# A vision-tower tokenizer: matmuls on quarters of the array, softmax shares spread through DRAM, pixel sums shared by two engines

## The chip, the cores and the metric

The kernel runs on one core of one Trainium2 chip. Its time is the device time of one execution in microseconds (us). The engines of the core are TensorE (PE), which multiplies matrices into the eight banks of PSUM, VectorE (DVE), ScalarE (ACT), GpSimd (POOL), which here works on SBUF alone, and SyncE (SP), whose queue issues the DMAs.

## The reference, cut to what matters

The whole model is a tokenizer over 64 images, followed by two transformer layers. The change is in the tokenizer alone; the later stages (block attention, routed FFN, holographic attention, a mixture of 16 experts) stay as they are.

```python
# features: 64 images x 64 channels x 64 x 64 pixels, float32; patches of 4 x 4 pixels, 8 heads of 8 channels
x = features.reshape(b, c, h, s, w, s)                       # s = 4, h = w = 16
reduce_feats = x.mean((3, 5))...                             # 256 tokens an image: the mean of each patch
unf = ...reshape(b, c, hw, n).transpose(0, 2, 3, 1)          # n = 16 pixels of each patch
q  = _ln(reduce_feats, ln_q_w, ln_q_b) @ Wq.T                # one query a token
kv = _ln(unf, ln_kv_w, ln_kv_b) @ Wkv.T                      # a key and a value for every pixel
attn   = softmax(einsum('bhpd,bhpnd->bhpn', q * scale, k))   # over the 16 pixels of the patch
aggre  = einsum('bhpn,bhpnd->bhpd', attn, v)
return reduce_feats + aggre @ proj_w.T + proj_b
```

## The kernel before, in words

Two images make a pair: their 64 + 64 channels fill the 128 partitions, and 32 pairs follow one another through a pipeline that is written out by hand, engine by engine, in `tokenizer` (L192). A pair has 4096 pixels a partition (2 MB in all), in 8 chunks of 512. Four buffers hold four pairs of pixels.

Every engine runs its own list of steps; step n works on several pairs. TensorE makes the keys of pair n+1 (`key`, L420) and, behind them, the values of pair n (`value`, L434), and does the statistics of pair n+2 in between (`ahead_of`, L456). Weights are block diagonal (`twice`, L54), so one 128-row matmul of 256 columns (`pixel_mm`, L252) handles both images at once, and half of the array multiplies by zeros. Float32 matmuls show as two passes (records) each. The layer norm of the pixels is folded: centred weights, and the variance of each pixel from `mean_mm`, `var_mm` (L383, L392), whose 32-column results go to four column groups of one PSUM bank, as those of `score_mm` do (L404).

VectorE multiplies keys by queries (L621), makes the softmax of pair n+1 between the value chunks of pair n (`softmax`, L647), multiplies values by their softmax weights (L634) and sums 16 pixels to one (`reduce`, L624). ScalarE squares the pixels (L521), takes exponentials and reciprocal roots, and normalizes the query (L555 to L569). GpSimd adds the 16 pixels of each patch in four halvings (`pool_pair`, L323).

A softmax share belongs to a head and a pixel, and it must reach the 8 channels of that head. For that the share is split into three bfloat16 parts (`hi`, `mid`, `lo`: L671, L673, L526, L350, L356), twelve small DMAs stack the parts (L297), TensorE multiplies the stack by a matrix of ones (`tok_stack`, `tok_spread`), and ScalarE copies the result out of PSUM (`tok_wide`, L548).

PSUM banks: keys 2 and 3, values 0 and 1, the spread shares 6 and 7, variance 4, scores 5; the query shares bank 3, the mean bank 2 and the projection bank 0. So TensorE makes chunk c of the keys when VectorE has used chunk c-2, and likewise for values.

SP's queue, in order: the twelve stack DMAs of a pair, then the reload of a pixel buffer whose values are all made (L300).

## Time and profile before

| | before |
|---|---|
| median of 3 runs | 2534.39 us (2531.97 to 2535.96) |
| profiled execution | 2535.57 us, its span 2533.4 us |
| busy over the span | PE 88%, DVE 72%, ACT 60%, POOL 18% |
| mean granted TensorE clock | 0.948 of full speed |
| the tokenizer's last instruction ends | 867.1 us from the start of the span |

Times within the trace are counted from the start of the span. A busy TensorE is not TensorE at its peak, since matmuls are pipelined and a record holds the fill and the drain too: of two 128x256 passes in a row, the second starts some 0.22 us after the first although each record is 0.38 us long. The granted clock is the share of TensorE's 2.4 GHz that was given; 0.5 is the lower of its two levels, 1.2 GHz.

### The profile page before, as it was taken

The page shows a single profiled execution, that of the slowest core. Times are in us where ns is not written, and L with a number is a line of the kernel's source. Part 1 is how long each engine was busy: PE and PEld are TensorE (multiplying, and loading weights), DVE is VectorE, ACT ScalarE, POOL GpSimd, SP SyncE. Part 2 cuts the span into 40 slices and gives each one's busy share as a digit, 9 for nine tenths or more (in the row PEclk, how much of TensorE's full clock was granted, in tenths as well). Part 3 has the DMA queues.
Part 4 walks back from the last instruction along what each step waited for, and adds up shares of the span by engine and source line. Part 5 has one row for each costly group of instructions (what it writes and reads, how often), then busy time and mean ns, then how long its engine had stood idle before and what let it go on. Part 6 is the DMA issues. An engine that isn't in the chain of part 4 may idle for free. (4 is left out here: it accounts for less than half of the span.)

```text
span 2533.4 us, 34980 instructions
## 1 busy us (share of the span) xinstructions
PE 2221.0 (88%) x10812; PEld 1175.7 (46%) x10812; DVE 1819.8 (72%) x3849; ACT 1523.0 (60%) x2714; POOL 455.7 (18%) x311
## 2 busy tenths in 40 slices
PE   6999999999999788888777777887869999999997
PEld 3555555555555456565444445554522323322232
DVE  3888888788888555555699947567567777777776
ACT  4665656565666367777577755665635555555553
POOL 4454544444454000000000010010000000000000
PEclk9999999999999888998799978998879999999998
DMA  4232232323231000000000010000000000000000
GB/s 187 80 100 99 89 108 84 113 82 114 81 116 47 13 1 1 0 0 0 1 1 0 0 25 1 0 0 0 0 1 1 9 8 4 8 4 8 8 5 13
DMA packets 44945, 89.32 MB, mean 35 GB/s; under 512 B 26192, under 2 KB 40528, under 8 KB 40528
## 3 DMA queue, kind: packets, MB, share of 16 engines
q1 hardware_dynamic: 44880, 88.52, 10.4%
q8 instruction: 33, 0.54, 0.1%
q14 instruction: 32, 0.26, 0.0%
HBM read 71.71 MB, written 4.19 MB: 30 GB/s over the span
## 5 line engine op out<-in xcount | busy, mean ns | idle before, releaser
L1882 DVE SCALAR_TENSOR_TENSOR mo_hid<-psum,mo_nb,mo_gbs 128x1024 f32<-128x1024 f32 x256 | 328.2, 1282 | 138.3 <-ACT mo_gbs L1751 97.6
L1751 ACT ACTIVATE mo_gbs<-psum 128x1024 f32<-128x1024 f32 x256 | 261.0, 1020 | 226.2 <-PE psum L1654 226.2
L1669 PE MATMUL psum<-mo_hid,mo_w2c 128*64 128x512 f32 x1024 | 276.1, 618 | 7.5 <-DVE mo_hid L1882 5.3
L548 ACT ACTIVATE tok_wide<-psum 128x512 f32<-128x512 f32 x256 | 152.6, 596 | 211.6 <-PE psum L250 208.2
L250 PE MATMUL psum<-tok_x,tok_wkc 128*128 128x256 f32 x1024 | 263.1, 392 | 17.9 <-ACT tok_qs L569 17.1
L250 PE MATMUL psum<-tok_x,tok_wvc 128*128 128x256 f32 x1024 | 265.4, 381 | 0.6 <-DVE tok_zp L634 0.6
L1663 PE MATMUL psum<-mo_hs,mo_stage 64*128 64x512 f32 x1024 | 264.1, 594 | 0.3 <-DVE mo_dsel L1937 0.3
L634 DVE TENSOR_TENSOR tok_zp<-psum,tok_wide 128x512 f32<-128x512 f32 x256 | 175.3, 685 | 118.1 <-PE psum L250 117.7
L250 PEld LDWEIGHTS psum<-tok_x,tok_wkc 128*128 128x128 f32 x1024 | 181.4, 189 | 85.1 <-ACT tok_qs L569 30.0
L250 PEld LDWEIGHTS psum<-tok_x,tok_wvc 128*128 128x128 f32 x1024 | 196.6, 192 | 39.1 <-DVE tok_zp L634 2.1
L1403 POOL TENSOR_TENSOR ho_mr<-ho_vps,ho_tab 128x256 f32<-128x256 f32 x32 | 23.2, 726 | 945.0 <-ACT ho_vps L1352 944.9
L621 DVE TENSOR_TENSOR tok_kq<-psum,tok_qs 128x512 f32<-128x512 f32 x256 | 173.4, 687 | 21.3 <-PE psum L250 15.5
L628 DVE TENSOR_REDUCE tok_z<-tok_zp 128x32 f32<-128x512 f32 x256 | 170.3, 675 | 0.0
L331 POOL TENSOR_TENSOR tok_half<-tok_x 128x2048 f32<-128x2048 f32 x32 | 145.9, 4558 | 18.1 <-DMA tok_x<-x 17.9
L1669 PEld LDWEIGHTS psum<-mo_hid,mo_w2c 128*64 128x64 f32 x1024 | 50.6, 134 | 199.7 <-DVE mo_hid L1882 145.6
L1809 POOL TENSOR_TENSOR mo_ya<-mo_ya,weights_sb 128x512 f32<-128x512 f32 x16 | 20.5, 1284 | 637.6 <-DVE mo_ya L1897 637.6
L521 ACT ACTIVATE tok_sq<-tok_x 128x1024 f32<-128x1024 f32 x128 | 124.2, 1041 | 3.9 <-DMA tok_x<-x 3.9
L1654 PE MATMUL psum<-mo_gts,mo_sel 48*128 48x512 bf16 x512 | 100.3, 388 | 10.3 <-ACT mo_gbs L1751 7.4
L1654 PEld LDWEIGHTS psum<-mo_gts,mo_sel 48*128 48x128 bf16 x512 | 24.6, 93 | 177.6 <-ACT mo_gbs L1751 136.8
L250 PE MATMUL psum<-tok_kq,consts_sb 128*32 128x512 f32 (+2 forms) x580 | 92.3, 585 | 15.4 <-DVE tok_spread L608 11.7
L1663 PEld LDWEIGHTS psum<-mo_hs,mo_stage 64*128 64x128 f32 x1024 | 99.9, 193 | 7.1 <-DVE mo_dsel L1937 0.8
L250 PE MATMUL psum<-tok_stack,tok_spread 96*128 96x512 bf16 x256 | 99.3, 388 | 3.4 <-DMA tok_stack<-tok_part 3.4
(299 smaller groups left out, 4292.3 us busy)
## 6 DMA issues: line engine op xcount, KB each, us to landing
tok_x<-x SPq DMA_DIRECT2D x32, 2048.0 KB, 7.6
tok_stack<-tok_part SPq DMA_DIRECT2D x384, 32.0 KB, 1.9
out<-mo_yb SPq DMA_DIRECT2D x64, 64.0 KB, 1.6
weights_sb<-weights_in SPq DMA_DIRECT2D x1, 1789.0 KB, 9.2
consts_sb<-consts SPq DMA_DIRECT2D x1, 1170.0 KB, 5.3
mo_stage<-experts_up SPq DMA_DIRECT2D x2, 512.0 KB, 6.3
mo_wdown<-experts_down SPq DMA_DIRECT2D x1, 512.0 KB, 8.7
```

The source lines that it names most:

```text
L250: return nc.tensor.matmul(out, lhsT, rhs, start=start, stop=stop, **kw)
L331: nc.gpsimd.tensor_tensor(h, v[:, :, 0:2], v[:, :, 2:4], ALU.add).then_inc(S["half"], 1)
L521: A(sq[:, c * CH:(c + 2) * CH], xt[:, at:at + 2 * CH], ACT.Square).then_inc(S["sq"], 1)
L548: A(wide[:, (c % 3) * CH:(c % 3 + 1) * CH], ps[:, WIDE[c % 2], :], ACT.Copy).then_inc(S["wide"], 1)
L621: V.tensor_tensor(patches(kq[:, c * CH:(c + 1) * CH]), patches(ps[:, KEY[c % 2], :]), over_pixels(qs[:, at:at + CP], CP), ALU.mult).then_i ...
L628: V.tensor_reduce(z[:, c * CP:(c + 1) * CP], patches(zp[:, (c % 3) * CH:(c % 3 + 1) * CH]), AX.X, ALU.add).then_inc(S["zred"], 1)
L634: V.tensor_tensor(zp[:, (c % 3) * CH:(c % 3 + 1) * CH], ps[:, VALUE[c % 2], :], wide[:, (c % 3) * CH:(c % 3 + 1) * CH], ALU.mult).then_inc ...
L1654: m = mm(ps[:, GB + img, :], sel[lo:lo + PARTS * NE, P * e:P * e + P], gts[s][lo:lo + PARTS * NE, :], start=True, stop=True)
L1663: m = mm(ps[:, HID + 2 * (e % 2) + img, :], stage[lo:lo + 64, FF * e:FF * e + FF], hs[s][lo:lo + 64, :], start=True, stop=True)
L1669: m = mm(ps[64 * img:64 * img + 64, Y, :], w2c[:, C * e:C * e + C], hid[e % 2][:, UT * img:UT * img + UT], start=False, stop=(e == NE - 1))
L1751: A(images(gbs[e % 2]), ps[:, GB:GB + 2, :], ACT.Copy).then_inc(S["gbs"], 1)
L1882: V.scalar_tensor_tensor(images(hid[e % 2]), ps[:, at:at + 2, :], nb1[:, e:e + 1], images(gbs[e % 2]), ALU.max, ALU.mult)\
```

## The change

Five things, all in the tokenizer:

1. Keys and values are made by 64x64 matmuls on the four quarters of the array (`quarter_mm`), one image a matmul; the value weights are taken crossed, so that image 0's values come out in partitions 64 to 127 and image 1's in 0 to 63. In one turn j of a step (`keys_and_values`) a chunk of keys of a later pair (pair n+2, and one chunk of n+1) and a chunk of values of pair n are made together. The projection's weights (`crossed`) and the order of the softmax rows take the crossing back.
2. Shares stay float32. VectorE writes them once, SP writes them to a DRAM scratch (`put_shares`), and eight DMAs read them back with each row repeated for 8 partitions, straight into `tok_wide` (`spread_shares`). The three parts, the stack, its matmuls and ScalarE's copies are gone.
3. GpSimd adds the upper 8 pixels of each patch of weighted values to the lower 8 (`add_pixels`); VectorE sums the 8 that are left.
4. Statistics run three pairs ahead instead of two (`AHEAD`), pixel loads and the pooling come in halves, and the query, mean and projection get PSUM banks 6 and 7.
5. The order of every engine's list is new.

```diff
-LAG = 5
+AHEAD = 3
+SHIFT = 1
...
+    KEY, VALUE = (2, 3), (0, 1)
+    VAR, SCORE, QUERY, MEAN = 4, 5, 6, 7
+    PROJ = QUERY
...
+    def keyed(n, s, j):
+        return (n + 2, (s + 2) % NX, j - SHIFT) if j >= SHIFT else (n + 1, (s + 1) % NX, NCH + j - SHIFT)
...
     def _(sp):
+        def put_shares(m, s):
+            sp.wait_ge(S["share"], m + 1)
+            for c in range(NCH):
+                sp.wait_ge(wide_in[c], past(m * 16 - 16))
+            sp.dma_start(shared[s % 2], share[:, :]).then_inc(put, 16)
+        def spread_shares(m, s, c):
+            row = 32 * (c % NG) + 16 * (c // NG)
+            if c == 0:
+                sp.wait_ge(put, m * 16 + 16)
+            sp.wait_ge(S["zmul"], past(m * NCH - NCH + c + 1))
+            sp.dma_start(wide[:, c * CH:(c + 1) * CH],
+                         shared[s % 2, row:row + 16, :].unsqueeze(1).broadcast_to([16, HD, CH])).then_inc(wide_in[c], 16)
...
+        def step(n, i, s):
+            more = there(n) and (not isinstance(n, int) or n + NX < NP)
+            if more:
+                sp.wait_ge(S["vx"], n * NCH + 4)
+                load(s, 0, i * NX + (NX + s))
+            if there(n + 1):
+                put_shares(n + 1, (s + 1) % NX)
+                for c in range(NCH):
+                    spread_shares(n + 1, (s + 1) % NX, c)
+            if more:
+                sp.wait_ge(S["vx"], n * NCH + NCH)
+                load(s, 1, i * NX + (NX + s))
...
     def _(pool):
+        def add_pixels(n, c):
+            v = patches(zp[:, (c % 4) * CH:(c % 4 + 1) * CH])
+            k = c % 4
+            pool.wait_ge(S["zmul"], n * NCH + c + 1)
+            pool.wait_ge(S["zred"], past(n * NCH + c - 3))
+            G.tensor_tensor(eighths(zh[:, k * (CH // 2):(k + 1) * (CH // 2)]), v[:, :, 0:PX // 2], v[:, :, PX // 2:PX], ALU.add)\
+             .then_inc(S["zadd"], 1)
...
+        def step(n, i, s):           # GpSimd; a = n + AHEAD
+            for j in range(NCH):
+                if j == 0 and there(a):
...
+                    first_rows(a, sa, 0)
+                if j == 1 and there(a):
+                    pool_rest(a, sa, 0)
+                if j == 2 and there(a):
+                    pool.wait_ge(x_in[sa][1], loads)
+                    first_rows(a, sa, 1)
+                if j == 3 and there(n + 1):
+                    weights_of(n + 1, (s + 1) % NX)
+                if j == 4 and there(a):
+                    pool_rest(a, sa, 1)
+                if there(n):
+                    add_pixels(n, j)
...
     def _(pe):
+        def quarter_mm(bank, w, slot, c, k, img, crossed):
+            n = STRIDE * IMG
+            at = slot * PIX + c * CH + k * n
+            lo = 64 * img
+            o = 64 - lo if crossed else lo
+            v = xt[lo:lo + 64, at:at + n].rearrange("p (i w j) -> p w i j", i=STRIDE, w=SIDE, j=STRIDE)
+            return mm(ps[o:o + 64, bank, k * n:(k + 1) * n], w[lo:lo + 64, lo:lo + 64], v)
+        def keys_and_values(n, s, j):
+            m, ms, c = keyed(n, s, j)
...
+            if has_key:
+                pe.wait_ge(S["kq"], past(m * NCH + c - 1))
+            if has_value:
+                pe.wait_ge(S["zmul"], past(n * NCH + j - 1)).then_inc(S["free"], 1)
+            for k in range(CH // (STRIDE * IMG)):
...
+                    for img in range(2):
+                        last = quarter_mm(KEY[c % 2], wkc, ms, c, k, img, False)
...
+                    for img in range(2):
+                        last = quarter_mm(VALUE[j % 2], wvc, s, j, k, img, True)
...
+        def step(n, i, s):           # TensorE; a = n + AHEAD
+            for j in range(NCH):
+                keys_and_values(n, s, j)
+                if j == 0 and there(a):
+                    mean_mm(a, sa, 0, loads)
+                if j == SHIFT and there(n + 1):
+                    score_mm(n + 1, 1)
...
+                if j == 7 and there(a):
+                    pe.wait_ge(S["qa"], a + 1)
+                    mm(ps[:, QUERY, TOK:2 * TOK], W("tok_wq"), qa[:, :]).then_inc(S["qq"], 1)
...
     def _(dve):
         def reduce(n, c):
-            dve.wait_ge(S["zmul"], n * NCH + c + 1)
+            dve.wait_ge(S["zadd"], n * NCH + c + 1)
...
-            V.tensor_reduce(z[:, c * CP:(c + 1) * CP], patches(zp[:, (c % 3) * CH:(c % 3 + 1) * CH]), AX.X, ALU.add).then_inc(S["zred"], 1)
+            V.tensor_reduce(z[:, c * CP:(c + 1) * CP], eighths(zh[:, k * (CH // 2):(k + 1) * (CH // 2)]), AX.X, ALU.add).then_inc(S["zred"], 1)
...
+        def step(n, i, s):           # VectorE; a = n + AHEAD
+            for j in range(NCH):
+                m, ms, c = keyed(n, s, j)
+                if there(m):
+                    key(m, ms, c)
+                if there(n):
+                    value(n, j)
+                    if j > 1:
+                        reduce(n, j - 2)
+                if j == 1 and there(n + 1):
+                    normed_scores(n + 1, (s + 1) % NX)
+                if j == 2:
+                    if there(n + 1):
+                        shifted(n + 1)
+                    if there(n - 1):
+                        token(n - 1, i, s - 1)
+                if j == 4 and there(n + 1):
+                    denominator(n + 1)
+                    shares(n + 1)
+            if there(a):
+                query_norm(a)
+            if there(n):
+                reduce(n, NCH - 2)
+            if there(a):
+                variance(a, sa)
+            if there(n):
+                reduce(n, NCH - 1)
```

In TensorE's step the turns left out are: j = 2, the projection of pair n-1 and the first half of the variance of pair a = n+3; j = 3, the second half of its mean; j = 5, the first half of the scores of pair n+2 and the centred query of pair a, which needs all of its pooled tokens; j = 6, the variance of that query and the second half of the pixels' variance. Steps run from n = -3 to 31, so that the first three only fill the pipeline. ScalarE's new list in a step: squares of the first half of pair n+3, the base of pair n, the exponential of pair n+1, squares of the second half, mean squared, query square, query root, the reciprocal root of pair n+2, and last the query of pair n+3 (L566 and L569 of before).

## Rows read from the trace of the kernel before

**Rows 1.** Window of one pair: PE, PEld, DVE, ACT, POOL busy, clock, DMA.

```profile
309.40:335.10 25.70, 25.03 (x130) 14.30 (x129) 20.77 (x36) 15.99 (x25) 12.11 (x7) 1.00 0.29 97
```

**Rows 2.** The line of the reload: duration ns min/median/max, first and last start.

```profile
L303 SPq DMA_DIRECT2D tok_x<-x x28: 336/361/1227, 83.3 to 778.1; - x28
```

**Rows 3.** Waits of VectorE, 75 to 830 us (total, times, longest).

```profile
DVE tok_zp L634 <- PE psum L250: 104.9, 145, 1.6
```

**Rows 4.** Groups by line, TensorE, 0 to 880 us (busy, mean ns, idle before).

```profile
L250 PE MATMUL psum<-tok_x,tok_wvc 128*128 128x256 f32 x1024 | 265.4, 381 | 0.6 <-DVE tok_zp L634 0.6
...
L250 PE MATMUL psum<-tok_stack,tok_spread 96*128 96x512 bf16 x256 | 99.3, 388 | 3.4 <-DMA tok_stack<-tok_part 3.4
```

**Rows 5.** Timeline of TensorE around 305 us (start, duration).

```profile
304.55 1.07 PE L250 MATMUL psum<-tok_sq,consts_sb 128*32 128x512 f32 x8
305.55 0.39 PE L250 MATMUL psum<-tok_stack,tok_spread 96*128 96x512 bf16 x1
305.77 1.03 PE L250 MATMUL psum<-tok_x,tok_wvc 128*128 128x256 f32 x4
```

**Rows 6.** Groups by line, TensorE, the last stage: half arrays.

```profile
L1669 PE MATMUL psum<-mo_hid,mo_w2c 128*64 128x512 f32 x1024 | 276.1, 618 | 7.5 <-DVE mo_hid L1882 5.3
...
L1663 PE MATMUL psum<-mo_hs,mo_stage 64*128 64x512 f32 x1024 | 264.1, 594 | 0.3 <-DVE mo_dsel L1937 0.3
```

**Rows 7.** Groups by line, the other engines, 0 to 880 us.

```profile
L628 DVE TENSOR_REDUCE tok_z<-tok_zp 128x32 f32<-128x512 f32 x256 | 170.3, 675 | 0.0
...
L334 POOL TENSOR_TENSOR tok_quarter<-tok_half 128x1024 f32<-128x1024 f32 x32 | 75.4, 2355 | 2.5
...
L350 POOL TENSOR_TENSOR tok_attn<-tok_attn,tok_part 128x512 f32<-128x512 f32 x32 | 37.0, 1156 | 95.2 <-DVE tok_attn L673 95.2
...
L690 DVE TENSOR_TENSOR tok_rstd<-psum,tok_mean 128x256 f32<-128x256 f32 x64 | 23.8, 414 | 0.0
...
L673 DVE TENSOR_TENSOR tok_attn<-tok_attn,tok_rden 128x512 f32<-128x512 f32 x32 | 22.1, 692 | 1.1
...
L341 POOL TENSOR_TENSOR tok_pooled<-tok_half 128x256 f32<-128x256 f32 x32 | 19.6, 612 | 2.5
L566 ACT ACTIVATE tok_kq<-tok_kq,weights_sb,tok_small 128x256 f32<-128x256 f32 x32 | 19.5, 608 | 0.0
...
L1004 DVE TENSOR_REDUCE at_kss<-at_ksq 128x4 f32<-128x256 f32 x2 | 0.8, 417 | 3.8 <-ACT at_ksq L950 3.8
```

**Rows 8.** Timeline of VectorE and GpSimd around 1562 us.

```profile
1561.65 1.04 DVE L1451 SCALAR_TENSOR_TENSOR ho_uk<-ho_tk,consts_sb 128x256 f32<-128x256 f32 x1
1561.69 0.73 POOL L1404 TENSOR_TENSOR ho_mi<-ho_vps,ho_tab 128x256 f32<-128x256 f32 x1
...
1562.62 0.47 DVE L1453 SCALAR_TENSOR_TENSOR ho_uq<-ho_tq,consts_sb 128x256 f32<-128x256 f32 x1
```

**Rows 9.** Timeline of TensorE in the attention stage: an idle stretch.

```profile
934.19 1.13 PE L787 MATMUL psum<-at_o,consts_sb 128*128 128x256 f32 x4 [2.87 <-DVE at_o L1042]
```

**Rows 10.** Windows of the attention stage: a stretch behind it, and the stage.

```profile
935.80:939.20 3.40, 3.40 (x16) 2.38 (x14) 2.48 (x6) 3.07 (x5) 0.00 (x0) 0.51 0.00 0
900.00:1220.00 320.00, 268.27 (x1350) 190.21 (x1349) 184.71 (x471) 232.89 (x560) 0.00 (x0) 0.94 0.00 0
```

**Rows 11.** DMA issues: count, KB each, median us to landing.

```profile
tok_x<-x SPq DMA_DIRECT2D x32, 2048.0 KB, 7.6
tok_stack<-tok_part SPq DMA_DIRECT2D x384, 32.0 KB, 1.9
out<-mo_yb SPq DMA_DIRECT2D x64, 64.0 KB, 1.6
...
mo_stage<-experts_up SPq DMA_DIRECT2D x2, 512.0 KB, 6.3
```

**Rows 12.** Timelines: the first pair's query, and the tokenizer's last instruction.

```profile
34.09 0.38 ACT L569 ACTIVATE tok_qs<-psum 128x256 f32<-128x256 f32 x1 [1.05 <-PE psum L250]
...
866.65 0.42 DVE L644 TENSOR_TENSOR tokens<-psum,tok_base 128x256 f32<-128x256 f32 x1 [0.79 <-PE psum L250]
```

More of the change, by code:

```diff
@@ L86, in shape_constants @@
                 head_sel[lo:lo + HD, a, row] = 1.0
-                for part in range(PARTS):
-                    spread[32 * part + row, a, lo:lo + HD] = 1.0
     k.add("var_sel", var_sel.reshape(P, -1))
@@ L199, in tokenizer @@
     NG = 4
+    HALF = PIX // 2
     def sb(name, cols, dt=F32):
@@ L224, in tokenizer @@
     rden = sb("tok_rden", CP)
[L225 to L229 removed]
+    share = sb("tok_share", CH)
+    wide = sb("tok_wide", NCH * CH)
+    zp = sb("tok_zp", 4 * CH)
+    zh = sb("tok_zh", 4 * CH // 2)
     z = sb("tok_z", TOK)
```

524 lines of the change are left out of this document (196 added, 328 removed).

## The prediction

> **What bounds the kernel now.** I read the windows first. In the tokenizer a pair takes 25.7 us, of which TensorE is busy 25.0, VectorE 20.8, ScalarE 16.0, GpSimd 12.1, at full clock [rows 1]. The reloads confirm the period: 27 intervals between 83.3 and 778.1 us, 25.73 us each [rows 2]. Then the waits: VectorE's main wait, 105 us in 145 pieces, is for TensorE's values [rows 3]. So TensorE sets the pace and VectorE, 5 us a pair below it, is next. Any change that only lightens TensorE is worth at most the distance to VectorE's own chain, and that chain is what I add up.
>
> **The change, part by part.**
>
> *Quarters on TensorE.* A chunk of values costs four passes of 256 columns, 1.03 us with the drain [rows 5], 0.26 us of busy time a pass over all 1024 [rows 4]; the keys cost the same. No row shows 64x64 tiles. The nearest rows are two column halves and two row halves: 276.1/1024 = 0.27 and 264.1/1024 = 0.26 us a 512-column pass, the same as a 256-column pass of the full array, so both kinds of halves run side by side [rows 4, 6]. The four column strips of the variance do too: 8 passes of 512 columns take 1.00 us until the next start [rows 5]. From above, quarters that don't overlap at all would cost 16 passes x 0.22 = 3.5 us a turn j; from below 0.87. I take full overlap, because both kinds of halves show it: key and value chunk together in some 0.95 us, 1.1 until VectorE can start. Removed are also eight spread matmuls (99.3/32 = 3.1 us of busy time [rows 4]). Left for a pair: 8 x 0.95 + 6 x 1.0 (mean, variance, scores) + 2.1 for four small products = 15.7 us.
>
> The Trainium skill (page "TensorEngine Tiling (Array Packing)", section "Gotcha 1: PSUM Pressure") says that row tiles can't use one PSUM bank at the same time. Here the quarters of image 0 and image 1 have different rows and one bank, in different partitions; the row halves of [rows 6] write two banks, so the trace doesn't decide it. By that rule the turn costs two at a time; what this makes of the time is the first rival.
>
> *VectorE.* Its 20.77 us lose half of eight sums of 512 (0.675 to the 0.417 of a 256-element sum: 2.06 us) and one normalization (0.69) [rows 1, 7]: 18.0 us. This is now the longest engine, and everything is behind it in order. The waits I add by walking one step:
> - End of the step: the query's normalization comes after chunk 7, ScalarE's 0.61 us [rows 7] follows, then TensorE's query product (0.5), and only then the first key and value chunk of the next step (1.1): 2.4 us with hand-overs. VectorE meanwhile has two half sums and the variance, 0.83 + 23.8/32 = 1.6 us [rows 7]. Stall 0.85.
> - Turn 1: TensorE puts four means (1.0) between chunk 0 and chunk 1, VectorE has only 1.3 us of key and value to cover 2.0. Stall 0.7.
> - Dependent pairs without cover (scores to maximum, sum to reciprocal to share): 0.5 together.
> In the other turns VectorE has 1.7 to 3.4 us against 0.95 to 2.5 of TensorE; no stall. This far the step is 20.1 us. The walk itself, in us from VectorE's start: key and value 1.3 a turn, a half sum 0.4, other operations 0.7 each. VectorE ends turns 0 to 7 at 1.3, 4.7 (scores, maximum), 7.4 (shift, token), 9.1, 12.6 (denominator, share), 14.2, 15.9 and 17.8, the query's normalization at 18.2 and the rest at 19.7. TensorE has the chunks of turns 1 to 7 ready at 2.0, 4.0, 6.5, 8.5, 9.9, 13.6 and 16.1; the sixth waits for the centred query, which needs GpSimd's pooled tokens at 12. The next chunk 0 is ready at 20.5.
>
> *GpSimd against VectorE.* GpSimd drops two 1.16 us operations and takes eight adds of 256 at 0.61: 12.1 - 2.3 + 4.9, and some 0.6 for pooling in halves, makes 15.3 us [rows 1, 7], below VectorE; its adds follow the value by two turns, which cover them. But one row is a warning: a VectorE operation with two SBUF inputs took 1.04 us beside a GpSimd operation that began with it, and 0.47 alone [rows 8]; it waited for GpSimd. The new step has two such operations, the shifted scores in turn 2 and the share in turn 4. In the walk the shifted scores come 0.8 to 1.5 us before GpSimd ends its 2.36 us first halving (L334's size, [rows 7]), the share may meet a shorter one. Bounds: 0 (they miss each other) and 2.4 + 1.0 us; I take 1.2 a pair.
>
> *TensorE's clock.* It is 1.00 in the tokenizer now [rows 1]. In the new step TensorE has nothing between its last chunk and the query product, about 3 us. The attention stage has such a stretch, 2.87 us waiting for VectorE [rows 9]; behind it 3.4 us ran at a granted 0.51, the 1.2 GHz level, and the whole stage averages 0.94 [rows 10]. The half-speed stretch would fall on the start of the next step, where VectorE waits for TensorE: up to 1.7 us if each step has it, 0 if none. I take 0.9.
>
> *The shares' way.* ScalarE loses eight copies and a conversion, off the path: it is idle 9.7 of 25.7 us already [rows 1]. The constants shrink by 128 KB, which I leave uncounted, 0.4 us at the rate below. The new way is put (256 KB to DRAM) and eight reads of 256 KB. Nothing in the trace repeats rows out of DRAM. A small DMA lands after 1.6 to 1.9 us, and 2 MB after 7.6, so a MB costs (7.6 - 1.9)/2 = 2.85 us and 256 KB 0.7 [rows 11]. From above, 512 KB in small packets landed after 6.3 us, 2.2 us per 256 KB if each moved alone [rows 11]. I take 0.7, the reading nearest in size of row. Then the put, issued at the share (12.6 us into the step), has landed at 15, the first chunk at 18, the eighth near 23; the first is needed at 21. Behind them on SP's queue is the second half of a pixel load, issued once the value of chunk 7 is made, landed about 5 us into the next step, where GpSimd (4.9) and the mean of turn 3 (6.3) want it. So the DMAs are just hidden, and this is the thinnest cover of the change. Each 0.1 us more a read moves that load by 0.8.
>
> *Start and end.* The first query is ready at 34.5 us now [rows 12]; half loads bring it to some 32. Two filling steps of 15 us follow, so the first full step begins near 62. 29 full steps, then three without statistics, keys and softmax in turn: 19 + 14 + 12 = 45 us.
>
> **Sum.** Period 18.0 + 0.85 + 0.7 + 0.5 + 1.2 + 0.9 = 22.2, with rounding of the walk 22.3. The tokenizer ends at 62 + 29 x 22.3 + 45 = 754 us instead of 867.1 [rows 12]: 113 less. Against the profiled execution of 2535.57 that is 2422; the median of the runs is 1.2 lower, so 2421. The later stages keep their code and their time.
>
> **The rivals.**
>
> *Quarters two at a time.* If the two images exclude each other, a turn costs 1.75 instead of 0.95. TensorE's list from the first chunk to the last is then 19.8 us, and the end of the step (VectorE 2.1, ScalarE 0.7, query 0.5, first chunk 1.75) brings 25.0; VectorE's lock is hidden, the clock adds 0.9: 25.9. 64 + 29 x 25.9 + 46 = 861: 2529, no change. For it: the unshown bank case above. Against it: column strips share a bank without loss [rows 5], and here the images' columns differ too. 0.13.
>
> *Neither lock nor clock costs.* Period 20.1 to 20.4: 62 + 29 x 20.2 + 44 = 692, and 2360. For it: the stage with such pauses still averages 0.94 [rows 10], and GpSimd may be ahead of the scores. Against it: [rows 8 to 10]. 0.18.
>
> *The reads of the shares bind.* This is the one on the other side. The eight reads stand in one queue in front of the second half of each pixel load. Beyond some 0.95 us a read, that load comes too late for GpSimd's halving and the mean, TensorE stops in turn 3 with the next chunk behind it, and VectorE with it; every step then waits for its own DMAs. At 1.33 us a read the period is 26 and nothing is gained; at 1.6 it is 28.3: 62 + 29 x 28.3 + 46 = 929, and 2597. For it: 2.2 is not excluded, each row is read eight times over. Against it: a MB in 2.85 us, and a DMA share of 0.29 now. 0.13.
>
> **How the numbers follow.** My forecast, between 2385 and 2480 by itself (period 21.2 to 24.4), has 0.56. The range of 2345 to 2535 adds the two rivals without the slow one and leaves out about 0.15. A difference of 0.2% is what a measurement of this kernel can tell from none. Faster: 0.56 + 0.18, two thirds of the quarters' rival (its time is spread around 2529) and a small part of the reads' rival, 0.84; same 0.04; slower 0.12.
>
> **What would show it.** Reloads some 22.3 us apart. Quarter matmuls of a turn within 1.1 us: if 1.75, the first rival. VectorE busy near 18 of a period, and its waits for TensorE at the first two chunks of a step. The shifted scores (shaped as L660) longer than 0.68 us, with a GpSimd operation ending under them: if they stay at 0.68, no lock. Granted clock in the tokenizer near 0.94. Waits for `tok_wide` or, at GpSimd, for the pixel loads: if these are above 1 us a pair, the reads bind. The prediction is wrong if the period lies outside 21.2 to 24.4, and its mechanism is wrong if VectorE's longest wait is for a DMA or for GpSimd.

## The result, and the profile after

| | before | after |
|---|---|---|
| median | 2534.22 us | 2487.50 us (2485.76 to 2490.15) |
| ratio to before | | 0.9817, interval 0.9800 to 0.9834 |
| profiled execution, its span | 2535.57, 2533.4 | 2488.81, 2486.7 |
| mean granted clock | 0.948 | 0.919 |
| tokenizer ends | 867.1 | 818.8 |
| the stages behind it | 1666.3 | 1667.9 |

The change makes the kernel 1.8% faster, 46.7 us, where 113 were forecast. All of it is in the tokenizer. In its own parts: the first full step starts at 66.6 us (62 forecast), 29 steps take 709.9 us or 24.48 each on the mean (22.3 forecast, 647 us), and what follows takes 42.3 (45). The 63 us that are missing are in the steps, 2.2 us in each on the mean. (A step is counted from VectorE's first key to that of the next step.)

Windows of the kernel after, columns as in [rows 1]: a step, and the stretch at its end.

```profile
412.10:415.50 3.40, 3.13 (x22) 1.37 (x26) 0.89 (x3) 2.01 (x4) 2.03 (x1) 0.52 1.06 262
...
391.64:415.54 23.90, 18.23 (x188) 6.78 (x184) 18.78 (x34) 10.86 (x16) 16.92 (x17) 0.93 0.63 186
```

TensorE fell from 25.0 us to 18.2, VectorE from 20.8 to 18.8, GpSimd rose from 12.1 to 16.9 [rows 1]. No engine fills the step any more, and TensorE runs 3.4 us of it at the 1.2 GHz level (0.52), as behind the pause in [rows 10].

Timeline of TensorE after: the passes of one turn.

```profile
405.96 0.43 PE L254 MATMUL psum<-tok_x,tok_wkc 64*64 64x256 f32 x2
405.97 0.43 PE L254 MATMUL psum<-tok_x,tok_wvc 64*64 64x256 f32 x2
406.22 0.38 PE L254 MATMUL psum<-tok_x,tok_wkc 64*64 64x256 f32 x2
...
406.65 0.38 PE L254 MATMUL psum<-tok_x,tok_wkc 64*64 64x256 f32 x2
406.67 0.38 PE L254 MATMUL psum<-tok_x,tok_wvc 64*64 64x256 f32 x2
```

Four quarters start together (each row holds two of them), the next four some 0.22 to 0.27 us later, much as one full pass does in [rows 5]: keys and values of a chunk take 0.95 us or so, as forecast. The Trainium skill's rule cited ahead ("TensorEngine Tiling (Array Packing)", "Gotcha 1: PSUM Pressure") would have them two at a time; here two row tiles with different columns share a bank at the same time, so the trace disagrees, and its rival falls.

Waits of VectorE after, 75 to 830 us (total, times, longest), as [rows 3].

```profile
DVE tok_kq L609 <- PE psum L254: 174.0, 119, 4.0
```

Waits of TensorE after, the whole trace.

```profile
PE psum L254 <- ACT tok_qsq L564: 80.9, 31, 2.7
PE psum L254 <- POOL tok_pooled L356: 74.8, 31, 4.9
```

VectorE waits for TensorE more than before (105 us), and TensorE waits 2.6 us a pair for the query's end and 2.4 for GpSimd's pooled tokens. The first of the two pauses stands in the prediction (about 3 us at the end of the step); the wait for the pooled tokens has no term in the sum.

Groups by line after (busy, mean ns | idle before), as [rows 7].

```profile
L364 POOL TENSOR_TENSOR tok_zh<-tok_zp 128x256 f32<-128x256 f32 x256 | 194.2, 760 | 222.4 <-DVE tok_zp L623 222.4
...
L617 DVE TENSOR_REDUCE tok_z<-tok_zh 128x32 f32<-128x256 f32 x256 | 104.4, 409 | 0.5 <-POOL tok_zh L364 0.5
...
L645 DVE TENSOR_TENSOR tok_score<-tok_score,tok_top 128x512 f32<-128x512 f32 x32 | 43.4, 1356 | 0.0
...
L658 DVE TENSOR_TENSOR tok_share<-tok_attn,tok_rden 128x512 f32<-128x512 f32 x32 | 24.2, 755 | 5.5 <-DVE tok_rden L652 4.7
```

DMA issues after, as [rows 11].

```profile
tok_x<-x SPq DMA_DIRECT2D x64, 1024.0 KB, 5.2
tok_wide<-tok_shared SPq DMA_DIRECT2D x256, 256.0 KB, 4.8
```

The half sums are as forecast. The shifted scores take 1.36 us instead of 0.68, so the lock of [rows 8] is there; GpSimd's additions take 0.76, not 0.61. The shares land in time: VectorE waited 2.4 us in all for them. The pixel load that stands behind their reads on SP's queue does not always; this is shown below.

Timeline of all engines after, the middle and the end of the step whose first key starts at 391.56 (start, duration, idle before).

```profile
396.85 2.37 POOL L341 TENSOR_TENSOR tok_half<-tok_x 128x1024 f32<-128x1024 f32 x1
397.63 2.14 DVE L645 TENSOR_TENSOR tok_score<-tok_score,tok_top 128x512 f32<-128x512 f32 x1
399.17 1.18 POOL L364 TENSOR_TENSOR tok_zh<-tok_zp 128x256 f32<-128x256 f32 x1
...
400.51 1.28 POOL L372 TENSOR_TENSOR tok_attn<-tok_score,tok_rstd 128x512 f32<-128x512 f32 x1 [0.15 <-ACT tok_score L532]
...
402.43 1.29 POOL L349 TENSOR_TENSOR tok_quarter<-tok_half 128x512 f32<-128x512 f32 x1
...
404.49 0.79 POOL L356 TENSOR_TENSOR tok_pooled<-tok_half 128x128 f32<-128x128 f32 x1
405.33 0.70 PE L254 MATMUL psum<-tok_pooled,consts_sb 128*128 128x256 f32 x2 [1.79 <-POOL tok_pooled L356]
...
409.73 0.69 DVE L609 TENSOR_TENSOR tok_kq<-psum,tok_qs 128x512 f32<-128x512 f32 x1 [1.03 <-PE psum L254]
...
411.71 0.60 ACT L564 ACTIVATE tok_qsq<-tok_qr,weights_sb,tok_small 128x256 f32<-128x256 f32 x1 [2.21 <-DVE tok_qr L599]
412.37 1.22 PE L254 MATMUL psum<-tok_qsq,weights_sb 128*128 128x256 f32 x2 [2.67 <-ACT tok_qsq L564]
413.52 0.69 PE L254 MATMUL psum<-tok_x,tok_wkc 64*64 64x256 f32 x2
```

Read it downwards. GpSimd's first additions (397 to 399) hold VectorE's shift, the shift then holds GpSimd's next addition (1.18 us), and the pooled tokens are done 13.7 us into the step (405.28), where the walk has them at 12. TensorE has waited 1.8 us for them with the chunk of turn 6 behind the wait, turn 7 is 2 us late against the walk (409.73), and after the second pause the query product takes 1.22 us and not 0.70, the passes of the next first chunk 0.69 and not 0.43: half clock.

The steps are not all alike. In 8 of the 29, GpSimd waited 0.9 to 2.7 us for the second half of the coming pair's pixels; these steps take 24.9 to 28.4 us, and most of those behind them some 22.9. The others take about 23.9. GpSimd's waits for pixels in the whole trace (the longest is the first load), and the timeline of a long step, first key at 189.42:

```profile
POOL tok_half L341 <- DMA tok_x<-x: 28.0, 10, 14.9
```

```profile
197.03 2.38 POOL L341 TENSOR_TENSOR tok_half<-tok_x 128x1024 f32<-128x1024 f32 x1 [2.35 <-DMA tok_x<-x]
...
204.95 1.22 PE L254 MATMUL psum<-tok_pooled,consts_sb 128*128 128x256 f32 x2 [4.00 <-POOL tok_pooled L356]
...
206.11 0.69 PE L254 MATMUL psum<-tok_x,tok_wkc 64*64 64x256 f32 x2
```

Here TensorE's wait for the tokens is 4.0 us instead of 1.8 (3.8 to 4.0 in all eight), and behind it too the passes run at half clock (0.69).

Where a step loses its time on the mean shows best in the starts of VectorE's turns, counted from the step's first key, mean of steps 2 to 28 of each trace (the walk without lock and clock in the first line):

| | turn 1 | 2 | 3 | 4 | 5 | 6 | 7 | query norm | next step |
|---|---|---|---|---|---|---|---|---|---|
| walk | 2.0 | 4.7 | 7.4 | 9.1 | 12.6 | 14.2 | 16.1 | 17.8 | 20.5 |
| after | 2.49 | 5.02 | 8.13 | 9.80 | 13.24 | 16.36 | 19.26 | 20.79 | 24.50 |
| query product later | 1.23 | 3.75 | 7.00 | 9.50 | 13.02 | 16.78 | 19.98 | 21.51 | 23.16 |
| centred query later | 2.67 | 5.19 | 8.09 | 10.19 | 13.58 | 15.11 | 17.29 | 18.84 | 22.71 |
| wide fill | 2.03 | 4.56 | 8.11 | 9.72 | 13.11 | 16.60 | 19.76 | 21.30 | 24.17 |
| scores in PSUM | 2.47 | 5.01 | 7.46 | 9.15 | 12.69 | 15.79 | 18.99 | 20.52 | 23.86 |
| both later | 1.42 | 3.95 | 6.40 | 13.37 | 16.96 | 18.48 | 20.02 | 21.54 | 23.18 |
| and pixels earlier | 1.67 | 4.20 | 6.99 | 9.62 | 13.05 | 14.57 | 17.27 | 18.84 | 20.49 |

When turn 5 starts, the changed kernel is 0.6 us behind the walk; it loses 1.5 more until turn 6 starts, 1.0 until turn 7 and 1.0 at the end.

### The profile page after: what moved, and what is told of

Read it like the earlier page. It is cut to its first block and busy times, and to the rows that moved or that the text cites. A ratio compares the mean times of both kernels' runs of the same rounds, so it can differ in the third digit from the quotient of the medians.

```text
span 2486.7 us, 39176 instructions
## 1 busy us (share of the span) xinstructions
PE 2024.7 (81%) x12588; PEld 944.7 (38%) x12604; DVE 1736.4 (70%) x3816; ACT 1360.5 (55%) x2426; POOL 604.3 (24%) x631
## 3 DMA queue, kind: packets, MB, share of 16 engines
q1 hardware_dynamic: 72528, 151.30, 20.5%
## 5 line engine op out<-in xcount | busy, mean ns | idle before, releaser
L254 PE MATMUL psum<-tok_x,tok_wkc 64*64 64x256 f32 x2048 | 303.8, 421 | 19.5 <-DVE tok_zp L623 18.8
L254 PE MATMUL psum<-tok_x,tok_wvc 64*64 64x256 f32 x2048 | 303.4, 421 | 5.6 <-DVE tok_zp L623 5.6
L1381 POOL TENSOR_TENSOR ho_mr<-ho_vps,ho_tab 128x256 f32<-128x256 f32 x32 | 23.2, 726 | 927.0 <-ACT ho_vps L1330 926.9
L364 POOL TENSOR_TENSOR tok_zh<-tok_zp 128x256 f32<-128x256 f32 x256 | 194.2, 760 | 222.4 <-DVE tok_zp L623 222.4
L254 PEld LDWEIGHTS psum<-tok_x,tok_wkc 64*64 64x64 f32 x2048 | 134.8, 143 | 242.5 <-issue 209.0
L1787 POOL TENSOR_TENSOR mo_ya<-mo_ya,weights_sb 128x512 f32<-128x512 f32 x16 | 20.5, 1284 | 638.6 <-DVE mo_ya L1875 638.6
L341 POOL TENSOR_TENSOR tok_half<-tok_x 128x1024 f32<-128x1024 f32 x64 | 152.6, 2385 | 29.2 <-DMA tok_x<-x 28.0
L254 PEld LDWEIGHTS psum<-tok_x,tok_wvc 64*64 64x64 f32 x2048 | 133.0, 143 | 12.8 <-issue 10.8
L532 ACT ACTIVATE tok_score<-tok_score 128x512 f32<-128x512 f32 x32 | 20.2, 630 | 176.6 <-DVE tok_score L645 176.6
L617 DVE TENSOR_REDUCE tok_z<-tok_zh 128x32 f32<-128x256 f32 x256 | 104.4, 409 | 0.5 <-POOL tok_zh L364 0.5
L254 PE MATMUL psum<-tok_qsq,weights_sb 128*128 128x256 f32 x64 | 31.8, 590 | 80.9 <-ACT tok_qsq L564 80.9
```

The source lines that it names most:

```text
L254: return nc.tensor.matmul(out, lhsT, rhs, start=start, stop=stop, **kw)
L341: G.tensor_tensor(o, v[:, :, 0:2], v[:, :, 2:4], ALU.add).then_inc(S["half"], 1)
L364: G.tensor_tensor(eighths(zh[:, k * (CH // 2):(k + 1) * (CH // 2)]), v[:, :, 0:PX // 2], v[:, :, PX // 2:PX], ALU.add)\
L617: V.tensor_reduce(z[:, c * CP:(c + 1) * CP], eighths(zh[:, k * (CH // 2):(k + 1) * (CH // 2)]), AX.X, ALU.add).then_inc(S["zred"], 1)
```

## The experiments

Three theories for the 2.2 us: **clock** (the pause before the query product and the half-speed stretch behind it), **pooled** (GpSimd's chain, and TensorE's wait with the sixth chunk behind it), **lock** (VectorE and GpSimd blocking each other). All ratios are to the kernel before.

**The query product later.**

```diff
+                if j == 0 and there(n + 2):          # behind the means of turn 0
+                    pe.wait_ge(S["qa"], n + 3)
+                    mm(ps[:, QUERY, TOK:2 * TOK], W("tok_wq"), qa[:, :]).then_inc(S["qq"], 1)
...
-                if j == 7 and there(a):
-                    pe.wait_ge(S["qa"], a + 1)
-                    mm(ps[:, QUERY, TOK:2 * TOK], W("tok_wq"), qa[:, :]).then_inc(S["qq"], 1)
```

> The step of the changed kernel takes 24.47 us on the mean where 22.3 were forecast. Here the query product leaves the end of TensorE's step and stands behind the pixel means in the first turn of the next step; nothing else moves. Theory clock (TensorE idles before this product until the query's norm and copy are done, falls to half speed in nearly every step, and the next step's first chunk is built at half speed): the pause goes, the stretch from the last turn's end to the next step's start falls from 3.7 to about 1.6 us, the granted clock goes from 0.92 to 0.98 or more, the step to about 22.3 us, the kernel to about 2426 us. Theory pooled (GpSimd's pooled tokens hold TensorE ahead of the sixth chunk, and that sets the step): the late turns 6 and 7 stay as they are and the gain is at most 0.5 us a step, about 2475. Theory lock (VectorE and GpSimd block each other): nothing changes, 2485 to 2490.

Measured: 2453.92 us, 0.9676 (0.9660 to 0.9692), 34 us less than the changed kernel. The end of the step went from 3.7 to 1.65 us, as the clock theory said. But turns 6 and 7 came later, and the clock rose to 0.925 only: TensorE, now earlier, waited longer for the pooled tokens. Its waits in that kernel:

```profile
PE psum L254 <- POOL tok_pooled L356: 89.8, 31, 5.2
...
PE psum L254 <- ACT tok_qsq L564: 24.5, 29, 1.8
```

The tokens were 75 us and the query's end 81 in the changed kernel. Both numbers of the clock theory, 0.98 and 2426, are missed.

**The centred query later.**

```diff
                 if j == 5:
...
-                    if there(a):
-                        pe.wait_ge(S["pooled"], 2 * a + 2)
...
-                        mm(ps[:, QUERY, 0:TOK], K("centre"), pooled[:, sa * TOK:(sa + 1) * TOK]).then_inc(S["qc"], 1)
                 if j == 6 and there(a):
-                    pe.wait_ge(S["qsq"], a + 1)
-                    mm(ps[:, QUERY, TOK:2 * TOK], K("mean"), qsq[:, :]).then_inc(S["qv"], 1)
                     var_mm(a, 1)
+                    pe.wait_ge(S["pooled"], 2 * a + 2)
...
+                    mm(ps[:, QUERY, 0:TOK], K("centre"), pooled[:, sa * TOK:(sa + 1) * TOK]).then_inc(S["qc"], 1)
+                if j == 7 and there(a):
+                    pe.wait_ge(S["qsq"], a + 1)
+                    mm(ps[:, QUERY, TOK:2 * TOK], K("mean"), qsq[:, :]).then_inc(S["qv"], 1)
```

> The centred query, for which TensorE waits for the pooled tokens, goes from before to behind the sixth chunk's keys and values, and the product of its squares one turn later. Theory pooled: turn 6 starts at about 14.3 us of a step and not at 16.4, turn 7 follows, the query's own norm comes later by at most 0.5, and the step loses about 2 us: 2428. Theory clock: the query's chain ends later by what is moved, so the pause before the query product does not shrink; at most 0.5 us a step, about 2475, or slower by up to 15. Theory lock: no change.

Measured: 2440.68 us, 0.9618 (0.9596 to 0.9641), 47 us less, 13 short of the pooled theory's number. Turn 6 starts at 15.1, 1.3 us earlier, turn 7 at 17.3, 2.0 earlier, and the query's norm with it. A step is 1.8 us shorter: this one wait carries most of the 2.2 that were missing in it.

**Filling the pause.** Two sizes of the same idea:

```diff
                 if j == 7 and there(a):
+                    pe.wait_ge(S["mean2"], a + 1)
+                    for _ in range(5):                # the second version: range(2), 512 columns of xt
+                        mm(ps[:, MEAN, 0:TOK], K("centre"), K("ones"))
                     pe.wait_ge(S["qa"], a + 1)
```

> Five extra products of the mean matrix's size, into a bank that is free there, stand in TensorE's pause before the query product; no wait changes. So the clock alone is tried. Theory clock: the half-speed stretch at the start of each step goes, the query product takes 0.70 us and not 1.22, the first chunk's passes a quarter of a microsecond and not half, the granted clock goes to about 0.97, and 0.9 to 1.4 us a step are won: about 2450. Theories pooled and lock: 2485 to 2500, the extra products cost nothing or a little.

Measured: 2532.15 us, 0.9983 (0.9973 to 0.9994), 45 us more than the changed kernel, in no theory's range. Its timeline of TensorE shows pauses that no engine releases:

```profile
688.93 0.70 PE L254 MATMUL psum<-tok_qsq,weights_sb 128*128 128x256 f32 x2 [0.31 <-ACT tok_qsq L567]
695.58 0.69 PE L254 MATMUL psum<-tok_x,tok_wkc 64*64 64x256 f32 x2 [5.95 <-issue]
```

Its page has more on the instruction queue (packets, MB, share):

```profile
q8 instruction: 85, 1.39, 0.2%
```

The changed kernel has 39 packets there. The five long pauses stand four steps apart, at the turn of the loop that holds four steps, each with a shorter one behind it; code loading is a reading that fits, and the version with fewer instructions tests it; no row names the cause of these pauses. Without these steps and the ones behind them, steps 2 to 28 take 24.55 us on the mean.

> The clock once more, by fewer instructions: two extra products of 512 columns stand in TensorE's pause before the query product, where five of 256 columns cost 45 us, most of it in pauses of up to 6 us at the turn of the loop over four steps, in which the instruction queue loaded 85 packets and not 39. If the half-speed stretch at the start of a step is a loss by itself: 0.7 to 1.4 us a step, 2450 to 2470. If the stretch only moves to the step's other pause, that for the pooled tokens, as the steps of the first fill without such a loop turn show (24.55 us on the mean, 24.47 in the changed kernel): 2480 to 2495. If the code still does not fit: 2505 or more, with pauses that have no releaser.

Measured: 2476.58 us, 0.9768 (0.9751 to 0.9784), 11 us less, with 39 packets again. The first chunk now runs at full clock in every step (the end of the step 2.87 instead of 3.71, turn 1 at 2.03 instead of 2.49), so the half clock costs 1.3 us a step there. But a step gains only 0.3, for the stretch has moved. Timeline of TensorE, one step:

```profile
490.96 0.70 PE L254 MATMUL psum<-tok_pooled,consts_sb 128*128 128x256 f32 x2 [4.01 <-POOL tok_pooled L356]
491.59 0.69 PE L254 MATMUL psum<-tok_x,tok_wkc 64*64 64x256 f32 x2
...
499.57 0.70 PE L254 MATMUL psum<-tok_qsq,weights_sb 128*128 128x256 f32 x2 [0.76 <-ACT tok_qsq L567]
500.20 0.43 PE L254 MATMUL psum<-tok_x,tok_wkc 64*64 64x256 f32 x2
```

Behind the query product (499.57) the passes now take 0.43; behind the wait for the pooled tokens, 4.0 us in this step, they take 0.69. The number lies between the ranges of the two theories.

**The scores in PSUM.**

```diff
-                pe.wait_ge(S["s1"], m)                # TensorE, ahead of the next scores
+                pe.wait_ge(S["shifted"], m)
...
-            V.tensor_tensor(score[:, :], ps[:, SCORE, :], rstd[...], ALU.mult).then_inc(S["s1"], 1)
+            V.tensor_tensor(ps[:, SCORE, :], ps[:, SCORE, :], rstd[...], ALU.mult).then_inc(S["s1"], 1)
...
-            V.tensor_tensor(patches(score[:, :]), patches(score[:, :]), over_pixels(top...
+            V.tensor_tensor(patches(score[:, :]), patches(ps[:, SCORE, :]), over_pixels(top...
```

> The normed scores of a pair stay in PSUM, and the shift reads them there, so that the instruction of VectorE that waits most often for GpSimd (1.36 us on the mean, 0.68 in the kernel before) has one input in SBUF where it had two. Theory lock: it takes 0.7 to 0.8 us again, GpSimd's additions and its tree of pixels are blocked less too, and the step loses 0.7 to 1.0 us: about 2461. Theories clock and pooled: the shift is shorter but the step ends where it did, 2480 to 2490; and if the reads from PSUM cost more than those from SBUF, slower by up to 10.

Measured: 2472.47 us, 0.9746 (0.9730 to 0.9763), 15 us less, a step 0.6 us shorter; the lock theory had forecast 0.7 to 1.0 and 2461, the two others 2480 to 2490, so the number lies between them. The tile's row (durations min/median/max) shows the shift free of GpSimd:

```profile
L645 DVE TENSOR_TENSOR tok_score<-psum,tok_top x32: 676/680/683, 52.8 to 781.4; 128x512 f32<-128x512 f32 x32
```

The Trainium skill ("SBUF — State Buffer", "Who interferes with whom") says that a VectorE instruction with two SBUF inputs contends with a GpSimd instruction that reads SBUF, that one with at most one SBUF input (outside VectorE's two-port modes) does not, and that the order of issue decides who is blocked. The traces agree: the shift took up to 2.47 us with two SBUF inputs and at most 0.68 with one, and in the step shown above it waited for the addition that began before it (396.85) and then held the one that came after (399.17).

**The pixel sums back on VectorE.**

```diff
-                if there(n):
-                    add_pixels(n, j)
...
-            V.tensor_reduce(z[...], eighths(zh[...]), AX.X, ALU.add).then_inc(S["zred"], 1)
+            V.tensor_reduce(z[...], patches(zp[...]), AX.X, ALU.add).then_inc(S["zred"], 1)
```

> One part of the change is undone: VectorE sums all 16 pixels of a patch of the weighted values, and GpSimd's eight additions of a pair are gone. VectorE has about 2.1 us a step more (the wide sum 0.67 and not 0.41), GpSimd 6 us less. Theory pooled: GpSimd has its pooled tokens in time, the wait of TensorE for them (75 us over the kernel) goes, turns 6 and 7 are back by 2.5 us, VectorE's longer turns give 1 to 2 us of it up: 2440 to 2475. Theory lock: fewer blocks on both engines, in the same direction. Theory clock: the pause at the end of the step stays, turns are longer: 2500 to 2545. The forecast's own sum, in which VectorE is the bound: plus 2.1 us a step, about 2548.

Measured: 2526.64 us, 0.9977 (0.9967 to 0.9987), 39 us more, inside the clock theory's range and below the forecast's own sum. The pooled theory's number is missed, though TensorE's wait for the tokens fell from 75 to 30 us; its wait for the query's end rose from 81 to 113. VectorE lost more than the sums, since GpSimd's halvings now meet the share (groups by line):

```profile
L656 DVE TENSOR_TENSOR tok_share<-tok_attn,tok_rden 128x512 f32<-128x512 f32 x32 | 63.7, 1989 | 5.5 <-DVE tok_rden L650 4.7
```

2.1 us of sums and 1.2 of lock (1.99 against 0.755) go on top of VectorE's step.

**The full array.**

```diff
-                    for img in range(2):
-                        last = quarter_mm(KEY[c % 2], wkc, ms, c, k, img, False)
+                    last = whole_mm(KEY[c % 2], wkc, ms, c, k)      # 128 rows, 256 columns; values likewise
```

> The other part is undone: keys and values of a chunk by passes over all 128 rows, as many columns each, and the rest (shares from the scratch, GpSimd's additions) stays. The values stay in the order of the quarters, so they meet the other image's shares; the time is what counts. If the quarters carry the gain: TensorE needs 32 passes of 0.216 us more a step, 7 us, it has no pauses left, the clock is back near 1.00, a step takes 25.5 to 26.5 us and the kernel 2515 to 2545. If the gain comes from elsewhere (the columns that were stacked for the shares, the shorter sums): 2480 to 2500.

Measured: 2547.07 us, 1.0057 (1.0041 to 1.0074), a step 26.5 us. The quarters are worth 60 us, and without them the rest of the change is a small loss. The length is 2 us above the first range (2515 to 2545), the step at its upper end; the clock is not as forecast (0.934 and not near 1.00): TensorE still pauses for the query, 2.2 us a step.

**Both products later, and the scores in PSUM on top.** The edits of above together.

> Both of TensorE's two long waits of a step are moved behind work that is ready: the query product into the next step's first turn, and the centred query behind the sixth chunk. Alone the first gave 34 us and the second 47. If pause and late pooled tokens are two losses that add: about 2407. If each pause also brings its own half-speed stretch, which only moved to the other wait when one of them was taken away, then more than the sum: the step to 19.8 to 20.5 us, the clock to 0.97 or more, 2365 to 2385. If one loss has two names (the query's chain as a whole bounds the step): about 2435, no better than the second alone.

> Both moves, and the normed scores kept in PSUM, which alone gave 15 us. If the lock is a loss of its own: 13 to 20 us below the kernel with both moves. If the shortened turn only leaves TensorE or the pooled tokens as the bound: within 5 us of it.

Measured: 2440.29 us, 0.9622 (0.9593 to 0.9651), and 2433.30 us, 0.9610 (0.9586 to 0.9634). The two gains don't add: both later is no faster than the centred query alone. That is the number of the third theory, one loss with two names, but the trace shows another bound. The scores on top make no difference that the intervals show. TensorE's largest wait in the kernel with both later is a new one:

```profile
PE psum L254 <- DMA tok_x<-x: 106.6, 28, 6.1
```

Its timeline, all engines, one round of that wait:

```profile
435.01 4.70 SPq L294 DMA_DIRECT2D tok_x<-x  x2
...
442.79 1.46 PE L254 MATMUL psum<-tok_x,consts_sb 128*32 128x512 f32 x8 [3.66 <-DMA tok_x<-x]
442.81 2.37 POOL L341 TENSOR_TENSOR tok_half<-tok_x 128x1024 f32<-128x1024 f32 x1 [4.27 <-DMA tok_x<-x]
...
445.82 1.26 POOL L372 TENSOR_TENSOR tok_attn<-tok_score,tok_rstd 128x512 f32<-128x512 f32 x1
446.19 0.69 DVE L609 TENSOR_TENSOR tok_kq<-psum,tok_qs 128x512 f32<-128x512 f32 x1 [5.12 <-PE psum L254]
...
448.99 0.69 DVE L658 TENSOR_TENSOR tok_share<-tok_attn,tok_rden 128x512 f32<-128x512 f32 x1 [0.20 <-DVE tok_rden L652]
...
450.06 0.33 SPq L301 DMA_DIRECT2D tok_shared<-tok_share  x1
...
452.19 5.03 SPq L309 DMA_DIRECT2D tok_wide<-tok_shared  x8
...
457.46 0.38 SPq L294 DMA_DIRECT2D tok_x<-x  x1
```

This is a loop: the load of the pixels' second half (435.0), 7.8 us later TensorE's means (442.8), behind them the keys for which VectorE waits 5.1 us (446.2), at the end of that turn 4 the share, then put, eight spreads, and behind these on SP's queue the next load (457.5). This round takes 22.45 us, a step of this kernel 23.2 on the mean. GpSimd's additions and weights wait for the same load, but the weights are done at 447.1 and the share starts at 449.0, right behind VectorE's own turn: they are no link of it. The two waits that were moved away had hidden most of this loop.

**Cutting the loop**, on top of both later: the load between the fourth and the fifth spread; GpSimd's weights ahead of its additions; both; both with the scores in PSUM.

```diff
-                for c in range(NCH):
+                for c in range(4):
                     spread_shares(n + 1, (s + 1) % NX, c)
             if more:
                 sp.wait_ge(S["vx"], n * NCH + NCH)
                 load(s, 1, i * NX + (NX + s))
+            if there(n + 1):
+                for c in range(4, NCH):
+                    spread_shares(n + 1, (s + 1) % NX, c)
```

```diff
+                if j == 2 and there(n + 1):
+                    weights_of(n + 1, (s + 1) % NX)
-                if j == 2 and there(a):
+                if j == 3 and there(a):
                     pool.wait_ge(x_in[sa][1], loads)
                     first_rows(a, sa, 1)
-                if j == 3 and there(n + 1):
-                    weights_of(n + 1, (s + 1) % NX)
```

> On top of both late products (2440 us, no better than the centred query alone): the load of the second half of a coming pair's pixels, which SP issued behind all eight spreads of the shares, stands between the fourth and the fifth. Theory loop: in the kernel with both moves the step is a loop through SP's queue. A half issued at 435.0 landed at 442.8 and held TensorE (3.7 us) and GpSimd (4.3 us); GpSimd's weights of the shares stand behind that half's additions, the shares behind those, the put at 450.1 behind the shares, the eight spreads behind the put, and the next half at 457.5 behind them: 22.45 us, the step's length. Four spreads of 0.63 us and their 1 MB go from ahead of the load: landing 4 to 5 us earlier, the step at what the engines need, 20.5 to 21.5 us, 2370 to 2400. Rival rate: the transfers as such are too slow (a half takes 7.5 us and not 5.2), wherever they stand: 2430 to 2445.

> On top of both late products, SP's order as it was: GpSimd makes the weights of the coming pair's shares ahead of its first additions of the second half of the pixels, and not behind them. Theory loop: cut at another place, for the shares no longer wait for the pixels; the put comes 4 to 6 us earlier, the last spread then waits for the seventh value of VectorE and the load follows it at the end of a step: 2375 to 2405. Rival rate: 2430 to 2445. A rival of its own: GpSimd waits for the exponentials with the additions behind it, and its pooled tokens come later than before: slower than 2440 by up to 20.

> Both cuts of the loop together, on top of both late products. Theory loop: once it is cut, the second cut gives little: 2365 to 2395, within 10 us of the better one alone; TensorE's waits are under 1 us each, the clock 0.96 or more. Rival rate: 2425 to 2445.

> The same with the normed scores kept in PSUM. The shift alone was worth 15 us on the changed kernel and 7 on the one with both moves, where the loop took what it gave. Theory loop and lock: with the loop cut it is worth 10 to 20 us again, 2350 to 2380. If TensorE's own work bounds the step by then: within 5 us of the kernel without it.

Measured: 2368.81 us, 0.9351 (0.9328 to 0.9373); 2429.84, 0.9583 (0.9567 to 0.9599); 2384.10, 0.9405 (0.9389 to 0.9421); 2380.87, 0.9398 (0.9371 to 0.9424). The load's place alone brings 71 us, to just under its forecast, and the theory that the transfers are too slow wherever they stand falls. In that kernel the load goes out in the middle of the spreads and TensorE waits 1.3 us instead of 3.7 (timeline):

```profile
435.91 1.07 PE L254 MATMUL psum<-tok_x,consts_sb 128*32 128x512 f32 x8 [1.32 <-DMA tok_x<-x]
...
444.00 2.44 SPq L309 DMA_DIRECT2D tok_wide<-tok_shared  x4
...
447.23 0.34 SPq L294 DMA_DIRECT2D tok_x<-x  x1
447.68 3.03 SPq L309 DMA_DIRECT2D tok_wide<-tok_shared  x4
```

The weights' place missed its forecast (2430 is the number of the refuted rival): it did not cut the loop, which goes through TensorE's list. In that trace TensorE stands 3.6 us for the pixels (until 474.95) with the keys of turn 4 behind it, VectorE's share, at the end of turn 4, starts 6.3 us after that (481.26), and the loads are 22.55 us apart (467.12 and 489.67). With both cuts the time is inside its range, but 15 us above that of the load's move alone where 10 at most were forecast, the clock is 0.93 and not 0.96, and TensorE still waits up to 3.9 us; why the weights ahead cost 15 us there was not tried further. The scores on top of both cuts bring 3 us, within the 5 of the second theory.

**What is left.** Four last questions: the load's move alone on the changed kernel, the scores in PSUM on the best kernel, and the load two spreads earlier (the wide fill, above, was the fourth).

> The changed kernel with the one move of SP's queue alone. If the loop through SP's queue comes up only once the two late products are gone from its way: no gain, 2480 to 2495, for in the changed kernel GpSimd waited 28 us in all for these pixels and TensorE none. If it set the step there already, under the names of the two pauses: 2430 to 2460.

> The best kernel so far (both late products and the second half of the pixels loaded between the fourth and fifth spread, 2369 us), with the normed scores kept in PSUM, and GpSimd's order as it was. There the shift still takes 1.02 us on the mean and up to 2.80. Theory lock: the shift back at 0.70, 0.3 us on VectorE a step, and GpSimd's chain as much earlier: 2350 to 2362. If the shift's delays lie where VectorE waits anyway: 2364 to 2375. If a shift that is never late makes GpSimd's first additions and its weights collide with other two-input instructions of VectorE instead: slower by up to 10.

> The best kernel with the scores in PSUM, the load between the second and the third spread. In the best kernel TensorE still waits 22 us in all for these pixels, and 43 for the pooled tokens that follow from them. Theory loop: earlier by two spreads of 0.6 us and 0.5 MB, half of these waits goes: 8 to 25 us under the kernel with the load behind the fourth. Rival: the load then waits in SP's queue for TensorE's last values of the step with six spreads behind it, and VectorE waits for its shares: slower by 5 to 30.

Measured: 2470.86 us, 0.9744 (0.9728 to 0.9760); 2363.00, 0.9310 (0.9290 to 0.9329); 2373.48, 0.9356 (0.9341 to 0.9372). In the changed kernel SP's order is worth 17 us, between the two forecasts: the wait for the pooled tokens falls from 75 to 55 us, in a full step TensorE now waits at most 2.1 us for them and GpSimd at most 0.6 for pixels, and the steps of 25 to 28 us are gone. So the late pixels cost the changed kernel some 17 us, and the rest of the loop shows only behind the two waits. The scores bring 6 us on the best kernel by the medians, at the edge of what these intervals tell; the traced execution, the slowest of its four, has no shorter step (20.8 us against 20.4). Two spreads earlier is too early: VectorE then waits 82 us in all for its shares, which now come behind the load, as that run's rival said.

The fastest version by its median has the load between the fourth and fifth spread, both products later and the scores in PSUM: 2363 us, 6.9% under the kernel before.

## Why the prediction was wrong, and where it was right

Right: full overlap of the quarters; VectorE's half sums; the shares themselves in time; the later stages untouched; a lock on the shifted scores; a half-speed stretch at the start of a step; and the walk's turns 1 to 5, which the changed kernel passes 0.6 us late with the lock in them. The period, 24.48 us, lies outside the 21.2 to 24.4 that the prediction named. Its sign for a wrong mechanism did not come: VectorE's longest wait is for TensorE. But TensorE in turn waited for GpSimd, which that sign could not see.

- **The step that failed is the pooled tokens "at 12".** The walk has TensorE's chunk of turn 6 ready at 13.6 us on that ground, with no working for the 12, and the sum has no term for TensorE's wait. In the step shown they came at 13.7, over all 29 steps between 13.5 and 15.7; chunk 7 was ready 2 us later than the walk's 16.1, and VectorE stood before it (1.03 us). With the lock as forecast the walk has the query's norm at 19.0; it came at 20.8 on the mean. These 1.8 us in 29 steps are 52 of the 63 missing in the steps, and moving the wait gave 47 back. Of the other 0.4 us a step, 0.3 is a slip in the sum: the walk ends at 20.5, and the sum went on from 20.1.
- **The pixel load was not hidden in every step.** The prediction has it just in time behind the eight reads. In 8 of 29 steps it came late for GpSimd, and the pooled tokens with it; moving the load on SP's queue alone gave 17 us, which are part of the 63.
- **GpSimd was judged by its sum.** 15.3 us of work were "below VectorE", but the place of one result in GpSimd's order decided. Its additions took 0.72 us undisturbed and 0.76 on the mean where the term said 0.61; and the lock, put on VectorE alone, blocked GpSimd too (1.18, 0.79). With that lock gone (scores in PSUM) the tokens still came no earlier than 13.0 in any full step, so the lock alone does not account for the miss. VectorE's own share of the lock is 0.73 us a step (0.67 on the shift, 0.06 on the share) against the 1.2 taken.
- **The clock's 0.9 was too small, within its bounds of 0 to 1.7.** A step's end takes 2.87 us at full clock (the wide fill) and 3.71 on the mean, 0.84; turn 1 adds 0.46 on the mean, together 1.3. And TensorE made a second pause, 2.4 us on the mean, which stands in no term: when the first was filled, the half-speed stretch followed the second. The clock in the tokenizer was 0.90, not near 0.94.
- **Start and end**: the fill took 4.6 us more, the tail 2.7 less.
- **The rivals.** Quarters two at a time: refuted by the starts. Neither lock nor clock: both showed. The reads of the shares: the eight went out 0.63 us apart, near the 0.7 taken, and did not bind most steps; but the place that this rival named, the pixel load behind the eight reads with TensorE's means and next chunk behind it, is what bound the next kernel, at 22.45 us in the round shown, once the two waits were gone. It was priced by the speed of a read; moving the load ahead of four of them, at the same speed, cut the loop.

How the 2.2 us divide can't be said exactly: by differences of the medians, 34, 47, 15 and 17 us for the four moves alone, 47 for the first two together, 124 for all four. They don't add as the terms of a sum would.

## What to carry to other kernels

When a bound engine is relieved, add up the rings that close from one step to the next (a load, the engines it passes, the queue in which the next load stands), not only each engine's busy time: with no engine above 79% of the step, a ring set it. In an engine that works in order, put a product that waits for a slower engine behind work that is ready, and in a DMA queue put the transfer that starts the next round ahead of those that only have to arrive. Test two late waits together as well as alone: behind them a third bound may stand, as the loop through SP's queue did here.

## What the runs showed of the hardware that was not expected

- The lock between VectorE and GpSimd works both ways: a 128x512 shift took up to 2.47 us instead of 0.68, the share 1.99 on the mean in one kernel instead of 0.69, and a GpSimd addition 1.18 instead of 0.72.
- Four 64x64 passes, two to a bank, start together, the next four 0.22 to 0.27 us later.
- Pauses of TensorE that nothing releases, 36 us in all and the longest 6.0, came with 85 packets on the instruction queue instead of 39, after five small products had been added to each step; with two larger ones it was 1.7 us and 39 packets, as without any (1.8 us, 39).
